# Order of the prologue of an adaLN block with NF4 weights: codes ahead of x, sums ahead of the fold, LayerNorm batches 2 and 3 ahead of x1

**Profile.** How to read it: one execution, slowest core, us unless ns; L and a number is a source line. 1 busy time by engine, 2 the same in 40 slices (tenths; PEclk the granted TensorE clock), 3 DMA queues, 4 the chain that set the end, 5 groups by cost and what they waited for, 6 DMA issues and landing times.

```text
span 889.3 us, 12126 instructions
## 1 busy us (share of the span) xinstructions
PE 848.8 (95%) x3938; PEld 394.6 (44%) x3938; DVE 478.0 (54%) x592; ACT 362.6 (41%) x445; POOL 239.8 (27%) x175
## 2 busy tenths in 40 slices
PE   4758999999999899999999999999999999999998
PEld 4323444444444344444444444444444444444443
DVE  6779665777777755577777428782112112112212
ACT  7566766566666300156666311113303302311320
POOL 2146451232332100022222314433312311321330
PEclk9978999999999999999999999999999999999999
DMA  8872420243432373222220506670030001001001
GB/s 300 310 143 82 132 71 1 72 98 95 95 94 71 95 179 93 83 72 71 71 71 1 205 33 118 141 183 19 0 84 35 0 24 47 0 12 59 0 0 47
DMA packets 57020, 73.54 MB, mean 83 GB/s; under 512 B 38144, under 2 KB 40064, under 8 KB 55328
## 3 DMA queue, kind: packets, MB, share of 16 engines
q1 hardware_dynamic: 56992, 73.18, 29.7%
HBM read 59.81 MB, written 4.96 MB: 73 GB/s over the span
## 4 chain that ended last, share of the span: by engine, by line
PE 64%; DMA 0%; POOL 0%; DVE 0%; SPq 0%; issue 0%; ACT 0%; POOLq 0%; DVEq 0%; ACTq 0%
PE bank L1311 22%; PE bank L1107 11%; PE bank L1109 11%; PE bank L1108 11%; PE lora_bank L1327 10%; DMA weights_region<-gates 0%; PE lora_bank L1174 0%; POOL scratch_region L498 0%; SPq L391 0%; DVE weights_region L1063 0%; PE lora_bank L1176 0%; POOL hidden_region L465 0%; DVE scratch_region L970 0%; DVE weights_region L1066 0%; ACT hidden_region L579 0%
## 5 line engine op out<-in xcount | busy, mean ns | idle before, releaser
L465 POOL TENSOR_TENSOR hidden_region<-scratch_region,hidden_region 128x512 f32 x112 | 149.9, 1339 | 501.9 <-ACT hidden_region L579 501.9
L970 DVE SCALAR_TENSOR_TENSOR scratch_region<-bank,scratch_region 128x512 f32<-128x512 f32 x112 | 77.5, 692 | 229.9 <-PE bank L1311 146.1
L1311 PE MATMUL bank<-x_region,dequant_region 128*128 (+1 forms) x896 | 194.0, 379 | 0.0
L535 ACT ACTIVATE dequant_region<-dequant_region 128x1536 f32<-128x1536 f32 (+1 forms) x101 | 152.9, 1546 | 41.5 <-DVE dequant_region L730 34.9
L1107 PE MATMUL bank<-x_region,weights_region 128*128 128x512 f16 x448 | 169.8, 379 | 0.0
L1108 PE MATMUL bank<-x_region,weights_region 128*128 128x512 f16 x448 | 169.8, 379 | 0.0
L1109 PE MATMUL bank<-x_region,weights_region 128*128 128x512 f16 x448 | 169.8, 379 | 0.0
L579 ACT ACTIVATE hidden_region<-scratch_region 128x512 f32 (+1 forms) x112 | 70.4, 628 | 176.6 <-DVE scratch_region L970 176.6
L1311 PEld LDWEIGHTS bank<-x_region,dequant_region 128*128 x896 | 87.7, 98 | 105.7 <-issue 0.3
L1327 PE MATMUL lora_bank<-down_weights_region,hidden_region 128*128 128x512 f16 x448 | 97.5, 379 | 0.9 <-DVE weights_region L1063 0.9
L1107 PE MATMUL bank<-down_weights_region,hidden_region 128*128 128x512 f16 x224 | 84.9, 379 | 2.6 <-POOL hidden_region L465 2.6
(11 more groups left out here) (133 smaller groups left out, 796.4 us busy)
## 6 DMA issues: line engine op xcount, KB each, us to landing
dequant_region<-in_scales_m SPq DMA_DIRECT2D x28, 384.0 KB, 5.1
z_region<-in_codes_m SPq DMA_DIRECT2D x9, 768.0 KB, 6.6
z_region<-in_codes_a SPq DMA_DIRECT2D x4, 1024.0 KB, 8.7
z_region<-in_x SPq DMA_DIRECT2D x8, 512.0 KB, 3.9
weights_region<-in_x SPq DMA_DIRECT2D x16, 256.0 KB, 2.6
dequant_region<-gates SPq DMA_DIRECT2D x16, 256.0 KB, 6.5
weights_region<-gates SPq DMA_DIRECT2D x16, 256.0 KB, 4.0
out<-weights_region SPq DMA_DIRECT2D x16, 256.0 KB, 2.0
```

The costliest lines, as they stand in the source:

```text
L465: pool.tensor_tensor(dst[:, 1], hidden_row[:, s], dst[:, 0], ALU.subtract).then_inc(hid_lo, 1)
L535: act.activation(dst, dst, ACT.Square, bias=bias, scale=scale).then_inc(sq_ready, 1)
L970: dve.scalar_tensor_tensor(hidden_row[:, s], up_bank[s], scale, hidden_row[:, s], ALU.mult, ALU.mult)\
L1311: last = pe.matmul(bk.rearrange("p (t n) -> p t n", t=4), F_gu[:, 2 * i + s, g, k * P:(k + 1) * P], h2T[:, bass.ds(4 * tg, 4), a, k], star ...
```

**Timings so far.**

| | before |
|---|---|
| median of 3 runs | 889.9 us (888.51 to 889.98) |
| the profiled execution's own time | 891.07 us |
| its span | 889.3 us, 12126 instructions |
| PE busy | 848.8 us (95%) |
| DVE, ACT, POOL busy | 478.0 us, 362.6 us, 239.8 us |
| mean granted TensorE clock | 0.988 |
| moved by DMA | 73.54 MB |

**Reference program.**

```python
h = layernorm(x) * (1 + ca) + sa                      # mod = silu(c) @ wmod gives sa, ca, ga, sb, cb, gb
attn = (q(h) + k(h) + v(h)) / 3.0                     # three dequantised linears, each with LoRA
x1 = h + o(attn)                                      # a fourth one
d = down(silu(gate(x1)) * up(x1))                     # dequantised, with LoRA, hidden width 1792
x = x + ga * (x1 + d)
h = layernorm(x) * (1 + cb) + sb
return x + gb * (silu(h @ Wg.T) * (h @ Wu.T)) @ Wd.T  # fp16 weights, hidden width 1792
```

**Patch.** On SyncE the load of codes 2 moves ahead of the LoRA pieces, and that of codes 3 ahead of x 2; two modulation weights move behind x 3. ScalarE takes the modulations of batches 0 and 1 earlier and the first two evictions of the sums later; the modulation of batch 2 moves ahead of the last eviction, that of batch 3 ahead of x1. VectorE and TensorE are put in a matching order. Batch 3 is transposed into the banks of batch 2.

```diff
         def ln_bank(L):
-            if isinstance(L, int) and L == 3:
-                return bank[4:6]
 ...
+            load_codes_a(2)
             sp.wait_ge(lora_out, 64)
 ...
             load_x(0)
             load_x(1)
-            load_codes_a(2)
-            for n in range(2, 6):
+            for n in range(2, 4):
                 load_wmod(n)
+            load_codes_a(3)
             load_x(2)
             load_x(3)
+            for n in range(4, 6):
+                load_wmod(n)
 ...
-            load_codes_a(3)
             load_x(4)
 ...
# ScalarE
                     square_a(u, i)
-                    if i == 3:
-                        attn_high(u - 1)
-                    if i == 5 and u == 2:
+                    if i == 3 and u == 2:
                         act.wait_ge(lora_out, 64)
                         ln_modulate(0, 0)
-                    if i == 2 and u == 3:
+                    if i == 0 and u == 3:
                         ln_modulate(1, 1)
+                    if i == (3 if u == 3 else 5):
+                        attn_high(u - 1)
+            ln_modulate(2, 2)
             attn_high(3)
 ...
-            ln_modulate(2, 2)
+            ln_modulate(3, 3)
 ...
             x1_high(0, 0)
-            ln_modulate(3, 3)
             x1_high(0, 1)
# VectorE
             clip_a(2, 1)
-            attn_low(0)
             mod_columns(0)
             product_a(1, 2)
             clip_a(2, 2)
+            attn_low(0)
+            linear_a(2)
             mod_second()
-            linear_a(2)
             product_a(2, 0)
             clip_a(3, 0)
-            ln_first(1)
             product_a(2, 1)
             clip_a(3, 1)
             attn_low(1)
             product_a(2, 2)
             clip_a(3, 2)
+            ln_first(1)
             linear_a(3)
             product_a(3, 0)
             attn_low(2)
             product_a(3, 1)
+            mod_gates()
             product_a(3, 2)
-            mod_gates()
# TensorE
-                wait(pe, ln_mod, 0 if isinstance(L, int) and 3 <= L <= 4 else L)
+                wait(pe, ln_mod, 0 if isinstance(L, int) and L == 4 else L)
 ...
             ln_transpose(0, xin[:, 0])
+            prep_attn(1)
             pe.wait_ge(modT_ready, 2)
             pe.wait_ge(rows2_ready, 1)
             fold(0)
-            prep_attn(1)
             ln_transpose(1, xin[:, 1])
 ...
             prep_lora(3)
-            prep_sums(3)
             pe.wait_ge(row_done, 1)
             ln_transpose(2, xin[:, 2])
+            prep_sums(3)
+            ln_transpose(3, xin[:, 3])
             fold_last()
 ...
                     if i == 2:
-                        pe.wait_ge(ln_mod, 3)
+                        pe.wait_ge(ln_mod, 4)
 ...
-                    b = {(0, 0): 3, (1, 0): 4, (1, 1): 5, (1, 3): 6, (2, 0): 7}.get((tg, k))
+                    b = {(1, 0): 4, (1, 1): 5, (1, 3): 6, (2, 0): 7}.get((tg, k))
 ...
                     if (tg, k) == (1, 2):
-                        pe.wait_ge(ln_mod, 4)
                         pe.wait_ge(put_mlp, 192)
```

**Predicted.** The prediction took TensorE to set the end from the first x1 product, and VectorE, with two waits for codes, to bound the prologue before it. Sum: 889.9 - 9 - 0.9 + 1 = 881 us, between 876.5 and 886.

**Effect.** The kernel now needs 1.3% less time.

The changed kernel takes 878.25 us (median of 4 runs, 877.56 to 878.74) against 889.68 us before (4 runs): 11.4 us less, a ratio of 0.9873 with a 95% interval of 0.9856 to 0.9890. The forecast was 881 us, between 876.5 and 886. The two profiled executions took 891.07 and 878.23 us, so the one before was 1.4 us above its median, and differences between the two traces come out that much larger than the 11.4 us.

A forecast was written before the change was run, and what follows sets the result against it.

The forecast's parts named there:

- main step: VectorE's prologue chain: both code waits shrink, 3 of 4.99 us and all of 5.96, giving 9 us by the last table product.
- TensorE waits for nothing that depends on the prologue once x1 has begun: From the first x1 product at 97.02 us to the last hidden tiles; bringing it forward shortens the kernel by that time.
- the second wait for codes (5.96 us): VectorE before 60.12 us, waiting for codes 3; claimed to go whole with their load ahead of x 2 and 3.
- the first wait: VectorE before 35.83 us, 4.99 us for codes 2; 3 us claimed gained, as VectorE must then wait for x 0 and 1.
- TensorE's 6.20 us wait for modulation 0: TensorE's prologue wait for ScalarE; claimed to shrink with modulation 0 two squares earlier, but nothing added, being off VectorE's chain.
- the transposes of batch 3 give 0.9 us: x1 stage on TensorE: their eight matmuls (99.61), 1.04 us partly overlapped, leave it, giving about 0.9 us.
- modulation 2 ahead of the last eviction costs 1 us: ScalarE, before the last eviction of the sums: some 2 us and a conversion, 1 us charged as ScalarE was idle there.
- normalising of batches 2 and 3 ends near 76 us: GpSimd, 3.28 + 8.11 us for power and normalising after statistics done near 64 us; ends just when TensorE asks for it.
- The feared loss: Codes delay LoRA pieces and folds, late normalising makes GpSimd's 11.4 us serial: loss of 2, 892 us; slower given 0.05.

**Why the prediction was right in time and wrong in its main step.**

The kernel became 11.4 us faster (878.25 us) where 8.9 us (881 us) was forecast, inside the range of 876.5 to 886. The main cause is two things that pay in full only together: the codes of units 2 and 3 are there when VectorE wants them, and ScalarE no longer stops in the middle of its squares for sums that TensorE has not made. (A unit is 1 MB of codes, a fold TensorE's product of one unit, and an eviction ScalarE's taking of a unit's sums out of PSUM.) Loads in the new order alone took 885.41 us beside 889.33; with the late evictions and the sums of unit 1 ahead of fold 0 added (and two small steps of VectorE, the low half of unit 0 and the second modulation rows, placed to match), the kernel took 878.29 us beside 888.88, the time of the whole change. The changed kernel with only these moves put back took 888.98 us, no faster than before.

- That TensorE waits for nothing that depends on the prologue once x1 has begun, so that an earlier start is kept: right. x1 began at 84.70 instead of 97.02 us, and a stretch of products some 500 us later began at 580.85 instead of 594.05, as early as that plus the 0.87 us of the transposes.
- That the second wait for codes (5.96 us) goes whole: right; codes 3 landed before VectorE wanted them at 47.67 us.
- That 2 of the 4.99 us of the first wait would stay, as x 0 and 1 would come late: wrong. The statistics began at 31.34 us straight behind the clip, without idle time. The last table product ended 11.0 us earlier where 9 us was forecast.
- That these two waits by themselves bring 9 us at the end of the table: this is the step that failed. With both loads moved and all else as before, both waits were gone from the trace, and the kernel gained 3.9 us. ScalarE stood 6.00 and 7.99 us in front of the evictions of units 0 and 1, and VectorE waited 2.56 and 3.70 us for the squares behind them. The kernel before had this in its profile: ScalarE waited 6.49 and 6.72 us for the same sums, and both waits ended (34.80 and 57.13 us) before the codes for which VectorE stood still were there (35.83 and 60.12 us), so VectorE never waited for ScalarE there. I counted the time that VectorE was seen to wait and did not ask which engine would be late next.
- That the sum came out near all the same was luck: the change also held the late evictions and the sums ahead of fold 0, which take these new waits away, and the prediction does not mention them.
- That TensorE's 6.20 us wait for modulation 0, ahead of the transposes of batch 1, is not on VectorE's chain and brings nothing: it became a wait of 2.07 us for normalising. With the modulations, statistics and transposes left in their old places the time was the same, 878.29 us, so these moves bring nothing that can be measured. Not counting them was right.
- That the transposes of batch 3 give 0.9 us: right in the x1 stage (0.87 us), but the kernel with these transposes, the modulations and the statistics in their old places began x1 1.01 us earlier and took the same time, so the 0.87 us did not shorten the kernel.
- That modulation 2 ahead of the last eviction costs 1 us as work of ScalarE: no run has this move alone. ScalarE stood idle for 6.13 us in front of it, and the eviction followed at once. By the trace the cost lies elsewhere: GpSimd's low half of batch 2, which follows the modulation, lay beside VectorE's last clips, which took 4.63 instead of 2.67 us, and TensorE waited 1.55 us for the low half of the sums behind them.
- That normalising of batches 2 and 3 ends near 76 us: it ended at 69.47 us, and TensorE did not wait for it. The feared loss, folds behind late LoRA pieces, did not come: TensorE's first LoRA products began at 28.54 instead of 29.24 us.

The new order alone gave only 1.7 us (887.61 us), because codes 3 still landed late (a wait of 5.89 us). How the gain divides between the late evictions and the sums ahead of fold 0 was not tried.

**What to carry to other kernels.**

A wait that is seen on the engine that bounds a stage can be worth less than its length, as the next engine in the ring may be late too (10.95 us of waits taken away gave 3.9 us here): before adding it up, read what the other engines wait for in the same stretch, as here ScalarE's 6.49 and 6.72 us. Where several engines work in program order, put an operation that waits for another engine behind those that the bounding engine needs next, and try a move of loads and a move of order together, since each may show little alone. Work that moves out of a busy stage into a full prologue may gain nothing: the 0.87 us here did not show in the time. And when one engine's work moves ahead, look at what it releases on the others and what that will lie beside.

**What the runs showed of the hardware.**

GpSimd took far longer beside VectorE's products. In the trace after, one normalising of 128x512 took 7.26 us where the shortest of the same line took 0.767 us; it ran over two products of VectorE (45.47 and 48.81 us, two SBUF inputs each) and the clips beside them.

```profile
45.44 7.26 POOL L454 TENSOR_SCALAR z_region<-z_region,constants_region 128x512 f32<-128x512 f32 x1
```

The Trainium skill (GPSIMD Engine Reference, Key points) says that GpSimd shares its SBUF interfaces with VectorE and contends with VectorE instructions in a 2-port perf mode or with two SBUF inputs; on the two SBUF inputs the trace agrees (7.26 us beside the products; four normalisings from 91.52 us, with no such product beside them, took 3.02 us together). VectorE pays too: the last four 128x512 products took 2.48 us before, with GpSimd idle, and 5.79 us after, where GpSimd's low halves of two batches lay beside them. First their row before, then the rows after:

```profile
84.36 2.48 DVE L753 SCALAR_TENSOR_TENSOR x_region<-down_weights_region,x_region 128x512 f32<-128x512 f32 x4
```

```profile
70.05 5.79 DVE L753 SCALAR_TENSOR_TENSOR x_region<-down_weights_region,x_region 128x512 f32<-128x512 f32 x4
```
```profile
69.43 4.66 POOL L460 TENSOR_TENSOR hidden_region<-scratch_region,hidden_region 128x1024 f16<-128x1024 f32 x2
```

The three last clips, with one SBUF input each, took longer in the same way: 4.63 us after, beside another such low half, and 2.67 us in the kernel that left the modulations in their old places, with GpSimd idle. What this costs the kernel was not measured by itself.

TensorE's granted clock was lower in some stretches that hold or follow its waits. From 60 to 80 us, where TensorE waited 6.20 us before, it was 0.66 before and 1.00 after, with 12.94 and 19.50 us busy (start:end, us, busy time of each engine with its instructions, granted clock, DMA share, GB/s). Busy time alone does not tell it: in the first 20 us the kernel before was busy for 7.44 us at a granted clock of 1.00.

```profile
60.00:80.00 20.00, 12.94 (x36) 5.68 (x37) 19.23 (x23) 17.26 (x19) 15.39 (x6) 0.66 0.18 67
```
```profile
60.00:80.00 20.00, 19.50 (x70) 7.80 (x68) 18.60 (x15) 13.19 (x16) 16.59 (x8) 1.00 0.45 108
```

With the loads alone in the new order, fold 0 came behind 2.86 us of idle time and its products began 0.43 us apart (46.49 to 51.19), half the rate of the same fold after (0.22 us apart). The granted clock was 0.50 from 46.11 to 51.20 us, the lower of the two levels, 1.2 instead of 2.4 GHz. By these rates the twelve products took some 2.5 us more (an estimate), in front of the sums that ScalarE was waiting for.
